# First products of two expert tiles moved ahead of the router's logits in the last cross stage

**Trace summary.** How to read it: one execution, slowest core, us unless ns; L and a number is a source line. 1 busy time by engine, 2 the same in 40 slices (tenths; PEclk the granted TensorE clock), 3 DMA queues, 4 the chain that set the end, 5 groups by cost and what they waited for, 6 DMA issues and landing times.

```text
span 393.2 us, 8125 instructions
## 1 busy us (share of the span) xinstructions
PE 347.8 (88%) x2657; PEld 263.5 (67%) x2658; DVE 256.1 (65%) x737; ACT 145.5 (37%) x177; POOL 128.7 (33%) x185
## 2 busy tenths in 40 slices
PE   6979968999997999997999998988777999999960
PEld 6755626866564866575776574866666999998960
DVE  3583264787648778547779556878775567666671
ACT  2335532144553144455134445243032333333410
POOL 2064320112238311327420435601023344343442
PEclk9999999999999999999999999989879999999995
DMA  7979001110000401000110000951102122212000
GB/s 260 365 245 316 19 2 53 55 44 12 2 3 14 147 0 53 0 0 0 56 51 0 0 0 0 310 173 41 31 14 71 54 71 64 77 54 74 21 18 0
DMA packets 22937, 27.21 MB, mean 69 GB/s; under 512 B 1953, under 2 KB 19772, under 8 KB 22917
## 3 DMA queue, kind: packets, MB, share of 16 engines
q1 hardware_dynamic: 20996, 22.60, 18.5%
q0 software_dynamic: 1920, 4.35, 3.1%
HBM read 19.64 MB, written 8.22 MB: 71 GB/s over the span
## 4 chain that ended last, share of the span: by engine, by line
PE 60%; DVE 21%; issue 7%; POOL 4%; ACT 4%; DMA 1%; DVEq 0%; SPq 0%; POOLq 0%; ACTq 0%
PE bank L662 10%; PE s_banks L734 9%; PE bank L749 8%; PE s_banks L861 7%; PE bank L884 7%; PE bank L804 3%; ACT at_space L512 3%; PE s_banks L779 2%; PE bank L817 2%; PE bank L872 2%; DVE mx L1215 2%; DVE stats L1174 2%; PE bank L758 2%; PE bank L647 1%; PE bank L654 1%
## 5 line engine op out<-in xcount | busy, mean ns | idle before, releaser
L512 ACT ACTIVATE at_space<-s_banks 128x2048 f32<-128x2048 f32 x40 | 75.2, 1880 | 94.3 <-PE s_banks L734 94.3
L382 POOL TENSOR_SCALAR_AFFINE_SELECT at_space<-at_space 128x512 f32<-128x512 f32 (+1 forms) x56 | 40.3, 735 | 119.7 <-ACT at_space L512 119.7
L734 PE MATMUL s_banks<-work 32*128 32x128 f32 (+3 forms) x512 | 45.8, 460 | 0.9 <-ACT at_space L512 0.4
L749 PE MATMUL bank<-at_space,work 128*32 128x128 f32 (+3 forms) x512 | 39.5, 451 | 7.6 <-POOL at_space L382 7.5
L479 POOL DMA_INDIRECT out<-tok,put x23 | 23.7, 1029 | 49.8 <-DVE tok L1531 48.6
L749 PEld LDWEIGHTS bank<-at_space,work 128*32 128x32 f32 x512 | 15.5, 113 | 33.6 <-issue 18.2
L734 PEld LDWEIGHTS s_banks<-work 32*128 32x128 f32 x512 | 22.4, 183 | 13.1 <-issue 5.9
L393 POOL TENSOR_TENSOR rstd<-ve,half 128x2 f32<-128x2 f32 x16 | 12.4, 777 | 48.3 <-DVE ve L1179 48.2
L580 ACT ACTIVATE tok<-s_banks 128x512 f32<-128x512 f32 x23 | 13.8, 599 | 33.1 <-PE s_banks L866 33.1
L1157 DVE COPY batch_space<-bank 128x512 f32<-128x512 f32 x16 | 11.1, 692 | 22.9 <-PE bank L749 22.9
L861 PE MATMUL s_banks<-w_hi,w_xqk_hi 128*128 x46 | 20.8, 453 | 2.0 <-DVE w_xqk_lo L1246 2.0
(11 more groups left out here) (241 smaller groups left out, 850.5 us busy)
## 6 DMA issues: line engine op xcount, KB each, us to landing
work<-in_x SPq DMA_DIRECT2D x8, 512.0 KB, 3.7
w_lo<-in_L_ffn_W SPq DMA_DIRECT2D x1, 4096.0 KB, 17.1
at_space<-in_L_ffn_W SPq DMA_DIRECT2D x4, 1024.0 KB, 11.5
at_space<-x_rows SPq DMA_DIRECT2D x23, 129.0 KB, 2.1
x_rows<-xr SPq DMA_DIRECT2D x1, 2838.0 KB, 13.6
work<-in_ctx SPq DMA_DIRECT2D x4, 512.0 KB, 3.7
out<-tok,put POOLq DMA_INDIRECT x23, 2.5
at_space<-in_L_attn_Wq SPq DMA_DIRECT2D x1, 256.0 KB, 2.9
```

The costliest lines, as they stand in the source:

```text
L382: ins = nc.gpsimd.affine_select(out=diag, in_=diag, compare_op=ALU.is_ge, fill=zero, base=0, pattern=[[0, diag.shape[1]], [1, P]], channel ...
L512: nc.scalar.activation(at[:, unit % 5 * STRIPS:(unit % 5 + 1) * STRIPS, :], s_space[:], ACT.Square, scale=float(F) ** -0.5).then_inc(s_tak ...
L734: last = nc.tensor.matmul(s_bank[a][:, col:col + L - j * P], k_all[rows, chunk, j * P:(j + 1) * P], q_of[parity][rows, chunk, j * P:L], st ...
L749: last = nc.tensor.matmul(av_bank[32 * a:32 * a + 32, j * P:L], v_ext[:, j, head_of(hg, a), :], at[:, unit * STRIPS + a, col:col + L - j * ...
```

**Timings so far.**

| what | value |
|---|---|
| median of 3 runs | 395.59 us |
| the profiled execution | 395.0 us, span 393.2 us |
| mean granted TensorE clock | 0.972 |
| TensorE busy | 347.8 us (88%) |
| VectorE busy | 256.1 us (65%) |
| ScalarE busy | 145.5 us (37%) |
| GpSimd busy | 128.7 us (33%) |
| the chain that ended last | TensorE 60%, VectorE 21%, issue 7%, GpSimd 4%, ScalarE 4%, DMA 1% |

**Computes.**

```python
# x: (4, 512, 256), ctx: (4, 512, 256); 16 heads of 16; 8 experts, hidden 512
x = layernorm(x + linear_attention(x) @ Wo)     # per chunk of 64: (q k^T)^2, causal, normalised
x = layernorm(x + cross_attention(x, ctx))      # causal softmax, keys and values as the reference mixes them
logits = (x @ w_red) @ normalised(wg).T         # 2048 tokens x 8 experts
gates = softmax(logits); idx = argmax(gates); score = max(gates)
h = gelu(x @ W1[idx] + b1[idx])                 # exact gelu, the token's own expert only
o = (h @ W2[idx] + b2[idx]) * score
out = layernorm(x + o)
```

**Change tried.** On TensorE the first products of tiles 0 and 1, without their bias, stand ahead of the logits: those of tile 0 before the second half of the rows is transposed, those of tile 1 after. The bias matmul that closes each sum comes behind the logits, and the ranks behind that. The transposes of tiles 5 and 6 (EARLY, EARLY + 1) come one tile later than before in the order of all engines, and two tiles more are written out ahead of the loop. Four keep_clock matmuls behind the first rows_T and two ahead of the logits are dropped. On VectorE the low halves of experts 3 to 5 stand at other places, and the halves of tiles 0 and 1 come ahead of the second half of the rows.

```diff
@@ -597,18 +597,28 @@
             gelu(0, 0)
             gelu(0, 1)
             tile_T(0, 2)
-            full = (SORTED - 3) // XG
+            def step(i, c, left=SORTED):
+
+                hidden_T(i, c)
+                if left > 2:
+                    gelu(i, c + 2)
+                if left > 3:
+                    tile_T(i, c + 3)
+
+            step(0, 0)
+            step(0, 1)
+            hidden_T(0, 2)
+            gelu(0, 4)
+            hidden_T(0, 3)
+            tile_T(0, EARLY)
+            tile_T(0, EARLY + 1)
+            gelu(0, EARLY)
+            full = (SORTED - 7) // XG
             with act.Fori(0, full) as i:
-                for u in range(XG):
-                    hidden_T(i, u)
-                    gelu(i, u + 2)
-                    tile_T(i, u + 3)
-            for t in range(full * XG, SORTED):
-                hidden_T(0, t)
-                if t + 2 < SORTED:
-                    gelu(0, t + 2)
-                if t + 3 < SORTED:
-                    tile_T(0, t + 3)
+                for u in range(4, 4 + XG):
+                    step(i, u)
+            for t in range(4 + full * XG, SORTED):
+                step(0, t, SORTED - t)
 
 
         @block.tensor
@@ -850,8 +860,7 @@
                     known[c] = pe.value_load(tile_e[0:1, part(i * XG + c, 1)], min_val=0, max_val=E - 1)
                 return known[c]
 
-            def up(i, c, known, ahead=()):
-
+            def up_products(i, c, known):
 
                 e = expert(i, c, known)
                 pe.wait_ge(xgT_ready, i * XG + c + 1)
@@ -861,9 +870,14 @@
                         nc.tensor.matmul(banks[2 + c % 2][:], half_x[:, k, :],
                                          half_w[:, bass.ds(e, 1), k, :].rearrange("p a h -> p (a h)"), start=first, stop=False)
                         first = False
+
+            def up(i, c, known, ahead=(), products=True):
+
+                if products:
+                    up_products(i, c, known)
                 for tile in ahead:
                     expert(i, tile, known)
-                nc.tensor.matmul(banks[2 + c % 2][:], ones_r, b1_halves[:, bass.ds(e * HID, HID)],
+                nc.tensor.matmul(banks[2 + c % 2][:], ones_r, b1_halves[:, bass.ds(known[c] * HID, HID)],
                                  start=False, stop=True).then_inc(h_full, 1)
 
             def hidden_T(i, c):
@@ -1029,27 +1043,27 @@
             keep_clock(5)
             cross_out(1, done)
             rows_T(ROUNDS, 0)
-            keep_clock(4)
             s_free()
             tile_T(0, 0)
+            tile_T(0, 1)
             keep_clock(6)
+            pe.wait_ge(w1_halved, E)
+            pe.wait_ge(ordered, 1)
+            known = {}
+            up_products(0, 0, known)
             rows_done = rows_T(ROUNDS, 1)
-            tile_T(0, 1)
-            keep_clock(2)
+            up_products(0, 1, known)
             bank = logits(rows_done)
-            pe.wait_ge(w1_halved, E)
             pe.wait_ge(ones_ready, 1)
-            pe.wait_ge(ordered, 1)
             pe.wait_ge(b1_back, 16)
-            known = {}
-            up(0, 0, known, (1,))
+            up(0, 0, known, (2,), products=False)
+            up(0, 1, known, (3,), products=False)
+            tile_T(0, 2)
             rank(ROUNDS, bank)
-            up(0, 1, known, (2,))
-            tile_T(0, 2)
             pe.wait_ge(g_empty, g.value(g.at))
             hidden_T(0, 0)
             tile_T(0, 3)
-            up(0, 2, known, (3,))
+            up(0, 2, known, (4,))
             pe.wait_ge(b2_back, 16)
             pe.wait_ge(w2_halved, E)
             down(0, 0, known)
@@ -1057,22 +1071,30 @@
             list_by(av_bank, 0, page_e[:, 0:1]).then_inc(listed, 1)
             hidden_T(0, 1)
             tile_T(0, 4)
-            up(0, 3, known, (4,))
+            up(0, 3, known)
             pe.wait_ge(routed, 1)
             down(0, 1, known)
+            hidden_T(0, 2)
+            up(0, 4, known, (5,))
+            down(0, 2, known)
+            hidden_T(0, 3)
+            tile_T(0, EARLY)
+            down(0, 3, known)
+            tile_T(0, EARLY + 1)
+            up(0, EARLY, known, (6,))
 
             next_experts = [pe.alloc_register(f"expert_{n}") for n in range(3)]
             for n, register in enumerate(next_experts):
-                pe.reg_mov(register, known[2 + n])
-            full = (SORTED - 5) // XG
-            assert 2 + full * XG + 2 < SORTED
+                pe.reg_mov(register, known[4 + n])
+            full = (SORTED - 7) // XG
+            assert 4 + full * XG + 2 < SORTED
             with pe.Fori(0, full) as i:
-                known = {2 + n: pe.snap(register, min_val=0, max_val=E - 1) for n, register in enumerate(next_experts)}
-                for u in range(2, 2 + XG):
+                known = {4 + n: pe.snap(register, min_val=0, max_val=E - 1) for n, register in enumerate(next_experts)}
+                for u in range(4, 4 + XG):
                     step(i, u, known, (u + 3,))
                 for n, register in enumerate(next_experts):
-                    pe.reg_mov(register, known[2 + XG + n])
-            left = 2 + full * XG
+                    pe.reg_mov(register, known[4 + XG + n])
+            left = 4 + full * XG
             known = {left + n: pe.snap(register, min_val=0, max_val=E - 1) for n, register in enumerate(next_experts)}
             for t in range(left, SORTED):
                 step(0, t, known, [t + 3] if t + 3 < SORTED else [], SORTED - t)
@@ -1480,18 +1502,16 @@
             first_lists()
             probs_T(1)
             variance(0)
-            low_halves([2])
+            low_halves([2, 3])
             dve.wait_ge(rows_stored, ROUNDS * (16 * TT) + 16)
             rows(ROUNDS, 0)
-            low_halves([3])
             cross_out(1)
+            tile_T(0, 0)
+            tile_T(0, 1)
+            rows(ROUNDS, 1)
             columns(0)
-            low_halves([4])
-            rows(ROUNDS, 1)
-            tile_T(0, 0)
             columns(1)
-            tile_T(0, 1)
-            low_halves([5])
+            low_halves([4, 5])
             logits(ROUNDS)
             low_halves([6])
             gates(ROUNDS)
@@ -1545,8 +1565,15 @@
             tile_T(0, 2)
             step(0, 0)
             last_list()
-            for c in range(1, 4):
-                step(0, c)
+            step(0, 1)
+            hidden_T(0, 2)
+            finish(0, 0)
+            residual(0, 1)
+            hidden_T(0, 3)
+            tile_T(0, EARLY)
+            finish(0, 1)
+            residual(0, 2)
+            tile_T(0, EARLY + 1)
             first_tail = tail.at
             full = (SORTED - 7) // XG
             with dve.Fori(0, full) as i:
```

**Forecast.** Bound by a VectorE, TensorE and GpSimd chain through the sixth tile's fetch, then TensorE without a gap: 5.4 us gained (end near 390.2), 3.4 given back at two in three, leaning to 393.2 us; range 389.6 to 395.6.

**After the run.** The edit hardly moved the run time (-0.45%).

| | before | after |
|---|---|---|
| median, same chips | 395.71 us | 393.88 us |
| ratio of the two, 95% interval | | 0.9955, 0.9933 to 0.9977 |
| span of the profiled execution | 393.2 us | 391.4 us |
| mean granted TensorE clock | 0.972 | 0.972 |

The account below looks back on a forecast made before the run.

Parts of the forecast that it names:

- a fall in the tiles themselves: TensorE's clock falls again after the new hole, now in the tiles, some 6.7 us at half rate; chance two in three.
- a gain of 5.4 us: Slots 3.3 us earlier plus the covered 2.19 us wait for the sixth tile's rows, for an end near 390.2 us.
- 3.4 for the clock: Part of the gain given back by a second clock fall, some 6.7 us at half rate in the tiles.
- the fall at two in three: Chance given to a second clock fall in the tiles; with it a little under 394 us was likeliest.
- The slots start 3.3 us earlier.: After the logits: ranks no longer behind the products, so slots start near 285.5 instead of 288.8 us.
- 1.5 was said: Second half of the rows about 1.5 us earlier, by VectorE subtracting two weight halves at other places.
- later than forecast: End of the logits, forecast near 282.6 us instead of 285.4 if the clock stays up.
- One more first product and one more second product cover the 2.19 us wait for the sixth tile's rows.: Ahead of the sixth tile's transposes: products of about 1.4 and 1.43 us cover the whole wait.
- the first one: The forecast's slots term: slots start near 285.5 instead of 288.8 us, 3.3 us gained.
- A new hole of about 4.4 us, a fall of the clock, 3.4 us given back.: TensorE idles between logits and third tile's products; the clock then falls for some 6.7 us; chance two in three.
- The way to slower: Clock falls already in products ahead of the logits, slots 1.5 us later, second fall costs 3.4 us: about 398 us.

**Why the prediction was right in its time, and which of its terms were not.**

**The cause.** The change gained 1.8 us because the routing chain behind the last cross stage ends earlier: the second half of the rows, the logits, the ranks, and the slots, which say where each row goes in the sorted list. The slots start 2.86 us earlier in distance from the last cross products (14.75 against 17.61 us). Two parts of the change bring this, by different links of the chain. With VectorE's two weight halves (1.22 us each) alone taken out of the way of the second rows, these rows came 1.59 us earlier, the slots 2.26 us, and the time was 0.74% below the kernel before. With the products alone moved ahead of the logits, the second rows came no earlier, but the logits took 1.85 us instead of 3.35 at the fallen clock and the ranks no longer stood behind the products: the slots came 1.21 us earlier, and the time was 0.76% lower. Both together bring 2.85 us at the slots, less than the sum of 3.47.

Of the 2.86 us a later fall of TensorE's clock gives 1.45 back ahead of the first tile's second products, and 0.16 more behind them. From the second to the fifth tile's second products 0.83 us is gained: the wait of 2.19 us for the sixth tile's rows is gone, and the later transposes bring a new one of 1.27 us. The sum, 2.86 - 1.45 - 0.16 + 0.83 = 2.08 us, is what the fifth tile's second products show (40.04 against 42.13).

**The time.** 393.2 us was forecast, with 389.6 to 395.6 as the range; 393.88 was measured. Earlier slots, a new hole and a fall in the tiles themselves were forecast and came. But two sizes were wrong and cancelled: a gain of 5.4 us less 3.4 for the clock against a measured 3.7 (2.86 + 0.83) less 1.6 (1.45 + 0.16). That the time came so near is in this part luck. The forecast's own sums are loose as well: 3.3 us for the slots and 2.19 for the wait make 5.5, not 5.4, and with the fall at two in three, 393.6 and 390.2 us weigh to 392.5, not 393.2.

**"The slots start 3.3 us earlier."** Right in kind, 0.4 us too much: 2.86 in distance. The second rows came 1.60 us earlier in distance (7.02 against 8.62; 1.5 was said). The logits kept the full clock and ended near 283.4 us; the last cross products started 0.26 us later in this execution, so that is 0.5 us later than forecast. In part this is because the rows were done at 279.18 us and TensorE, still at the first tile's products, took them up at 279.64. VectorE was then held by one weight half and the gates, as forecast: TensorE ended the ranks at 284.95 us, and the slots started at 286.18.

**"One more first product and one more second product cover the 2.19 us wait for the sixth tile's rows."** They cover it, but the term was mis-sized: the new order opens a wait of 1.27 us, which the forecast put at nothing. The fourth tile's second products now stand right behind that tile's own transposes, with nothing between to hide ScalarE's and VectorE's halves. With the later transposes alone, the stretch over these tiles became 0.74 us shorter, not 2.19. And the term does not add to the first one: with the slots already earlier, the rows are there almost in time. The change without the later transposes kept the gain at the slots (2.85 us), had about 0.1 us of wait at the sixth tile, and took 392.0 us, ratio 0.9903 (0.9873 to 0.9933) against 0.9955 (0.9933 to 0.9977) with them; by distance it was 1.64 us better. In this change the later transposes are a loss. Even the weight halves alone (0.9926) and the products alone (0.9924) measured a lower ratio than the whole change, though their intervals overlap with its own.

**"A new hole of about 4.4 us, a fall of the clock, 3.4 us given back."** Hole and fall came: 2.05 and 2.94 us of idle, since the first tile's transposes write the bank that the slots still read and VectorE makes the third tile's halves only behind the slots, the page list and one more weight half, and the granted clock at 0.50 (1.2 GHz) from 287.6 to 294.4 us. The price was mis-sized: the 3.4 us are half the length of the fall before, in which TensorE worked 6.98 of 7.00 us. In this one it worked 0.4 us ahead of the second hole, which took that loss up, and then from 290.96 to 294.40 us; half of those 3.44 us is 1.72, and the measured loss is 1.61. Most of it, 1.45, lay in the third tile's first products, 3.15 us up to the next products instead of 1.70. Filling the holes with 19 matmuls that nobody reads kept the clock at 1.00, brought everything from the second tile's second products on 1.4 us earlier and took 391.64 us, ratio 0.9886. The Trainium skill, "TensorE: Matmul & The Clock Gate", section "Terms", gives the penalty as about the time throttled times (1 - K/N), where K/N is the share of the clock pulses that is passed; an estimate by that rule for 6.8 us at half rate is 3.4 us. Taken over the whole fall the trace disagrees with it, with 1.61 us measured; taken over the 3.44 us of work it agrees.

**The way to slower** (a fall already in the products ahead of the logits) did not come: there the granted clock was 1.00, with products at 1.68 and 1.42 us.

**Open.** The measured gains of the two parts alone, 0.74% and 0.76% or about 3 us, are more than their traces show (0.84 and 1.46 us). A trace is one execution, and they differ. The traced execution of the kernel before, 395.0 us, was about 1 us faster than the medians beside which the two were measured (395.87 and 396.12). That of the weight halves alone, 396.15 us, was 3.5 us above its median: a second fall of the clock behind the wait for the sixth tile's rows took 1.5 us of it. The two slowest of its twelve executions had a mean granted clock of 0.962 and 0.963, the others 0.967 to 0.978, which fits other executions without such a fall, but no trace shows one. That of the products alone, 393.92 us, was 0.7 us above its median; its fall lasted 10.2 us and cost 0.8 us in the first tile's second products. The products were not tried apart from the dropped matmuls and from the halves of the first two tiles, which VectorE takes ahead of the second rows in the same run.

**What to carry to other kernels.**

A chain over several engines gains from what an engine in it can put off: here two VectorE instructions of 1.22 us each, taken out from ahead of the rows that the chain waited for, alone brought 2.26 of the 2.86 us at the slots. Two remedies for the same wait need not add: here, once the data came early, a reordering that hid their lateness left only its own new wait of 1.27 us, so try the change without it. Price a fall of the clock by the work that runs inside it (here 3.44 us on the path, in a fall of 6.8), and count filler matmuls by measured microseconds (0.23 us for one 128x128 in f32), not by records of the trace.

**What the runs showed of the hardware that was not expected.**

- The falls of the granted clock to 0.50 were of different lengths: 6.8 us before and after, 10.2 us (282.7 to 292.9) in the kernel with the later transposes alone, whose code up to there is that of the kernel before, 10.2 us (287.4 to 297.6) with the products alone, and 3.4 us in the second fall with VectorE's halves alone. With the later transposes alone the tiles started 0.81 us later than before, though the code ahead of them was the same.
- An idle of 2.19 us for the sixth tile's rows was followed by no fall before, and one of 2.08 us at the same place was followed by one (303.9 us) with VectorE's halves alone.
- An f32 matmul of 128x128 is two records of the trace: 16 show as 32 and take 3.82 us at full clock.
